# Feed-forward of a two-layer model on one core: when its first rows are turned, where the late rows are finished, and how the last chunk is closed

### What is the reference?

```python
x = x + tanh(g_xattn[0]) * mlstm(layernorm(x), ctx, ctx, ...)      # ends with a layernorm of each row of heads
...
def qat_lora_linear(x, W, b, A, B):
    Wq = fake_quant_weight(W)
    return einsum('bsi,oi->bso', x, Wq) + b + 2 * (x @ A.T) @ B.T
def ffn(h):
    h = qat_lora_linear(h, W_fc, b_fc, A_fc, B_fc)                 # 256 -> 1024, rank 16
    h = gelu(h)
    return qat_lora_linear(h, W_proj, b_proj, A_proj, B_proj)      # 1024 -> 256, rank 16
x = x + tanh(g_ffn[0]) * ffn(layernorm(x))
```

### What does the change do?

At the end of the mLSTM the transposes of the feed-forward's first chunk, and ACT's and DVE's rounding and splitting of it, are put ahead of the last two groups of the heads' values. At the start of the feed-forward DVE takes the statistics of chunk 1 first, and the late tiles' statistics, aggregates and normalisation are put between the splits of the first chunk's gelus; POOL's two computations of reciprocal roots change places, and the wait for the late tiles' addition moves into the loop. In the last chunk three of the four tiles are finished, turned and closed as a first part, and the fourth as a second.

```diff
@@ -687,10 +687,11 @@
                     if n > 0 and h == H - 1:
                         keep_outputs(n - 1, 3)
             for g in range(GROUPS):
+                if g == GROUPS // 2:
+                    for c in range(lora.KD):
+                        act.wait_ge(b_zt_done, c + 1)
+                        act.activation(lora.zt_hi[:, c, :], qk[:, c, :], ACT.Copy).then_inc(b_zt_hi_done, 1)
                 keep_outputs(B - 1, g)
-            for c in range(lora.KD):
-                act.wait_ge(b_zt_done, c + 1)
-                act.activation(lora.zt_hi[:, c, :], qk[:, c, :], ACT.Copy).then_inc(b_zt_hi_done, 1)
 
         @block.vector
         def _(dve):
@@ -767,10 +768,10 @@
                 if n >= 1:
                     normalise(n - 1)
                 one_more(n, 1)
-            normalise(B - 1)
             for c in range(lora.KD):
                 dve.wait_ge(b_zt_hi_done, c + 1)
                 dve.tensor_tensor(lora.zt_lo[:, c, :], qk[:, c, :], lora.zt_hi[:, c, :], ALU.subtract).then_inc(b_zt_lo_done, 1)
+            normalise(B - 1)
             dve.wait_ge(hp_read, B)
             dve.wait_ge(b_zt_lo_done, lora.KD)
             dve.wait_ge(b_z_done, BT)
@@ -827,14 +828,15 @@
                 pe.wait_ge(va_done, n + 1)
                 for g in range(GROUPS // 2):
                     values(n, g)
-            for g in range(GROUPS // 2, GROUPS):
-                values(B - 1, g)
-            turn_outputs(B - 1)
             pe.wait_ge(b_z_done, BT)
+            pe.wait_ge(c_done, (B - 1) * H + QUAD + PAIR)
             for c in range(lora.KD):
                 for t in range(BT):
                     mm = pe.transpose(qk[:, c, t * P:(t + 1) * P], lora.z[:, t, c * P:(c + 1) * P], ident[:])
                 mm.then_inc(b_zt_done, 1)
+            for g in range(GROUPS // 2, GROUPS):
+                values(B - 1, g)
+            turn_outputs(B - 1)
 
 
 
@@ -866,6 +868,7 @@
     HR = 3
     GR = 2
     EARLY = 5
+    LAST = T - 1
     HT = lora.late_hn.shape[1]
     with ExitStack() as ctx:
         def sb(name, shape, dt=F32):
@@ -930,9 +933,9 @@
                 act.wait_ge(low_done, n + 1)
                 act.activation(low[:], turned[:], ACT.Copy).then_inc(low_hi_done, 1)
 
-            def round_low2(n):
+            def round_low2(n, cols=slice(0, TOK)):
                 act.wait_ge(low2_turned, n + 1)
-                act.activation(low2[:], turned[:], ACT.Copy).then_inc(low2_hi_done, 1)
+                act.activation(low2[:, cols], turned[:, cols], ACT.Copy).then_inc(low2_hi_done, 1)
 
             def gelu(n, m):
                 act.wait_ge(hid_done, n * KF + m + 1)
@@ -957,7 +960,8 @@
                 if k == 3:
                     act.wait_ge(wc_scaled, 1)
                 act.activation(attn.w_hi[:, :, D * k:D * (k + 1)], w_raw[:, :, D * k:D * (k + 1)], ACT.Copy).then_inc(w_hi_done, 1)
-            round_low2(CHUNKS - 1)
+            round_low2(CHUNKS - 1, slice(0, LAST * P))
+            round_low2(CHUNKS, slice(LAST * P, TOK))
 
         @block.gpsimd
         def _(pool):
@@ -992,14 +996,14 @@
             pool.sem_inc(var_eps, 1)
             pool.sem_inc(rstd_done, 1)
             pool.memset(low2_rows[:], 0.0).then_inc(padded, 1)
-            late_rstds()
+            rstds(1)
             bias_x(0)
             pool.memset(attn.minus[:], -1.0).then_inc(minus_set, 1)
             pool.wait_ge(c_loaded[0], 16)
             pool.tensor_copy(attn.ct_hi[:], attn.c_raw[0][:]).then_inc(ct_hi_done, 1)
             pool.wait_ge(ct_hi_done, 1)
             pool.tensor_tensor(attn.ct_lo[:], attn.c_raw[0][:], attn.ct_hi[:], ALU.subtract).then_inc(ct_lo_done, 1)
-            rstds(1)
+            late_rstds()
             bias_x(1)
             late_update()
             with pool.Fori(1, CHUNKS - 1) as n:
@@ -1036,15 +1040,15 @@
                 dve.wait_ge(low_hi_done, n + 1)
                 dve.tensor_tensor(low[pair, :], turned[pair, :], low[pair, :], ALU.subtract).then_inc(low_lo_done, 1)
 
-            def keep_low2(n):
-                for t in range(T):
+            def keep_low2(n, some=range(T)):
+                for t in some:
                     dve.wait_ge(sums_done, n * T + t + 1)
                     dve.tensor_copy(low2_rows[:, t, 0:3 * G].rearrange("p (k g) -> p k g", k=3),
                                     y[t][:, D:WIDE].rearrange("p (k g) -> p k g", k=1).broadcast_to([P, 3, G])).then_inc(low2_kept, 1)
 
-            def split_low2(n):
+            def split_low2(n, cols=slice(0, TOK)):
                 dve.wait_ge(low2_hi_done, n + 1)
-                dve.tensor_tensor(low2[pair, :], turned[pair, :], low2[pair, :], ALU.subtract).then_inc(low2_lo_done, 1)
+                dve.tensor_tensor(low2[pair, cols], turned[pair, cols], low2[pair, cols], ALU.subtract).then_inc(low2_lo_done, 1)
 
             def split_gelu(n, m):
                 dve.wait_ge(gelu_hi, n * KF + m + 1)
@@ -1059,16 +1063,18 @@
                 dve.scalar_tensor_tensor(out=xs, in0=y[t][:, 0:D], scalar=lora.scale[:, 1:2], in1=xs,
                                          op0=ALU.mult, op1=ALU.add).then_inc(x_added, 1)
 
-            def late_stats():
-                for t in range(HT):
+            def late_stats(some):
+                for t in some:
                     dve.bn_stats(h_stats[:, t, :], lora.late_hn[:, t, :]).then_inc(h_stats_done, 1)
+
+            def late_aggregates():
                 for t in range(HT):
                     dve.wait_ge(h_stats_done, t + 1)
                     dve.bn_aggr(h_mv[:, t, :], h_stats[:, t, :]).then_inc(h_mv_done, 1)
 
-            def late_norm():
+            def late_norm(some):
                 dve.wait_ge(h_rstd_done, 1)
-                for t in range(HT):
+                for t in some:
                     hz = lora.late_hn[:, t, :]
                     dve.tensor_scalar(hz, hz, h_mv[:, t, 0:1], h_rstd[:, t:t + 1], ALU.subtract, ALU.mult).then_inc(h_normed, 1)
 
@@ -1096,17 +1102,22 @@
                 dve.sem_inc(done, T)
             for done in (zt_done, zt_hi_done, zt_lo_done):
                 dve.sem_inc(done, KD)
+            stat(1)
             split_low(0)
-            late_stats()
-            stat(1)
-            late_norm()
-            norm(1)
             for m in range(KF):
                 split_gelu(0, m)
-            dve.wait_ge(h_x_done, HT)
+                if m < 2:
+                    late_stats(range(2 * m, 2 * m + 2))
+                if m == 2:
+                    late_aggregates()
+                if m == 3:
+                    norm(1)
+                if m in (5, 6):
+                    late_norm(range(2 * (m - 5), 2 * (m - 5) + 2))
             dve.wait_ge(padded, 1)
             with dve.Fori(0, CHUNKS - 2) as n:
                 between(n, True)
+                dve.wait_ge(h_x_done, HT)
             between(CHUNKS - 2, False)
             dve.wait_ge(x_added, 2 * T)
             for j in range(attn.J):
@@ -1122,9 +1133,13 @@
             for j in range(attn.J):
                 dve.tensor_scalar(attn.z[:, j, :], x_all[:, j, :], a_mv[:, j, 0:1], a_rstd[:, j:j + 1],
                                   ALU.subtract, ALU.mult).then_inc(a_z_done, 1)
-            keep_low2(CHUNKS - 1)
-            split_low2(CHUNKS - 1)
-            for t in range(T):
+            keep_low2(CHUNKS - 1, range(LAST))
+            split_low2(CHUNKS - 1, slice(0, LAST * P))
+            keep_low2(CHUNKS - 1, range(LAST, T))
+            for t in range(2):
+                add_x(CHUNKS - 1, t)
+            split_low2(CHUNKS, slice(LAST * P, TOK))
+            for t in range(2, T):
                 add_x(CHUNKS - 1, t)
             dve.wait_ge(x_added, CHUNKS * T + T)
             dve.wait_ge(w_lo_done, 4)
@@ -1184,44 +1199,61 @@
                 pe.matmul(y[t][:, 0:WIDE], g_hi[:, m, cols], w2[:, m, :], start=(m == 0), stop=False)
                 return pe.matmul(y[t][:, 0:WIDE], g_lo[:, m, cols], w2[:, m, :], start=False, stop=(m == KF - 1))
 
-            def outputs(n, more):
-                if more:
-                    transpose_z(n + 1, 0)
+            def outputs(n):
+                transpose_z(n + 1, 0)
                 pe.wait_ge(gelu_lo, GR + n * KF + EARLY)
                 for t in range(T):
                     pe.wait_ge(x_added, n * T + t + 1)
                     for m in range(EARLY):
                         product(t, m)
-                if more:
-                    transpose_z(n + 1, 1)
+                transpose_z(n + 1, 1)
                 pe.wait_ge(gelu_lo, GR + n * KF + KF)
                 for t in range(T):
                     for m in range(EARLY, KF):
                         mm = product(t, m)
                     mm.then_inc(sums_done, 1)
-                    if more and t == 1:
+                    if t == 1:
                         lower(n + 1)
 
-            def turn_low2(n):
-                pe.wait_ge(low2_kept, n * T + T)
-                for t in range(T):
+            def outputs_last(n):
```

(33 more changed lines are left out.)

### What did one profiled run look like?

One profiled execution on the slowest core, in us unless ns is written; L12 is line 12 of the kernel. 1 busy time (PEld: TensorE's weight loads), 2 busy tenths in 40 slices (PEclk: granted clock), 3 DMA queues, 4 the chain that ended last, 5 costly groups with the idle time before them and its releaser, 6 DMA issues. The chain is left out here.

```text
span 1295.0 us, 28354 instructions
## 1 busy us (share of the span) xinstructions
PE 1149.4 (89%) x9384; PEld 968.5 (75%) x9385; DVE 885.4 (68%) x2036; ACT 705.5 (54%) x1579; POOL 425.8 (33%) x559
## 2 busy tenths in 40 slices
PE   4868887899995699999999868889899999997998
PEld 1336565798895466666666647889899999997998
DVE  5749996666663577777878726658666666764666
ACT  1369884546561266666666644336565555553553
POOL 1138884522202011110101001667123233232773
PEclk9969988899997599999999986889999999999999
DMA  9156541000005324343433206578355555553773
GB/s 323 52 194 219 196 164 50 1 0 0 0 0 97 73 65 109 73 111 81 94 93 76 51 3 220 205 244 282 118 189 163 167 166 167 161 178 121 251 234 109
DMA packets 97758, 165.12 MB, mean 128 GB/s; under 512 B 12231, under 2 KB 71899, under 8 KB 95355
## 3 DMA queue, kind: packets, MB, share of 16 engines
q1 hardware_dynamic: 87643, 136.11, 34.6%
q0 software_dynamic: 9264, 27.01, 6.7%
q10 hardware_dynamic: 752, 0.73, 0.2%
HBM read 104.07 MB, written 33.69 MB: 106 GB/s over the span
## 5 line engine op out<-in xcount | busy, mean ns | idle before, releaser
L1515 DVE TENSOR_REDUCE c_mx<-c_s 128x2 f32<-128x512 f32 x256 | 164.3, 684 | 74.5 <-PE c_s L1657 74.5
L1438 ACT ACTIVATE c_probs<-c_t 128x512 f32<-128x512 f32 x256 | 139.0, 595 | 8.5 <-PE c_t L1679 5.6
L2471 ACT ACTIVATE de_g_full<-de_hid,d_e_bias 128x256 f32<-128x256 f32 x156 | 77.4, 496 | 105.1 <-PE de_hid L34 105.1
L32 PE MATMUL de_hid<-de_zt_hi,d_e_hi 128*128 128x256 f32 x312 | 90.6, 290 | 1.4 <-DVE de_zt_lo L2495 1.4
L1376 POOL CAST c_ct_hi<-c_c_raw 128x512 fp32r<-128x512 f32 x15 | 9.2, 610 | 244.7 <-PE c_misc L34 244.7
L1657 PE MATMUL c_s<-c_kt,c_qt 48*128 48x256 f32 x512 | 65.0, 333 | 26.8 <-DVE c_mx L1515 26.8
L34 PE MATMUL de_y_ps<-d_w_hi,de_g_lo 128*128 x312 | 88.2, 283 | 0.0
L32 PE MATMUL de_y_ps<-d_w_hi,de_g_hi 128*128 x312 | 88.1, 282 | 0.0
L33 PE MATMUL de_y_ps<-d_w_lo,de_g_hi 128*128 x312 | 88.0, 282 | 0.0
L34 PE MATMUL de_hid<-de_zt_hi,d_e_lo 128*128 128x256 f32 x312 | 87.1, 279 | 0.0
L33 PE MATMUL de_hid<-de_zt_lo,d_e_hi 128*128 128x256 f32 x312 | 87.0, 279 | 0.0
(11 more groups left out here) (389 smaller groups left out, 3959.6 us busy)
## 6 DMA issues: line engine op xcount, KB each, us to landing
d_e_raw<-in_w SPq DMA_DIRECT2D x39, 514.0 KB, 4.1
a_mb<-a_maxima SPq DMA_DIRECT2D x16, 1024.0 KB, 7.7
d_z_in<-d_z_rows POOLq DMA_DIRECT2D x39, 256.0 KB, 3.9
d_y_rows<-de_ys SPq DMA_DIRECT2D x39, 256.0 KB, 2.2
c_kt<-c_k_hi SPq DMA_DIRECT2D x64, 128.0 KB, 3.1
c_qt<-c_q_hi SPq DMA_DIRECT2D x64, 128.0 KB, 3.3
d_zt_kept<-d_w_hi SPq DMA_DIRECT2D x32, 256.0 KB, 2.4
d_w_hi<-d_zt_kept SPq DMA_DIRECT2D x16, 512.0 KB, 4.4
```

What stands on the lines that cost most here:

```text
L32: tensor.matmul(out, lhs_hi, rhs_hi, start=start, stop=False)
L1438: act.activation(probs[h % PR][:], t_ps[k][:], ACT.Exp).then_inc(exp_done, 1)
L1515: dve.tensor_reduce(mx[n % 2][:, :, k, p:p + 1], s_ps[h % SB][:], AX.X, ALU.max).then_inc(max_done, 1)
L2471: act.activation(g_full[:, m, :], hid[m][:, 0:TOK], ACT.Gelu, bias=bias[u][:, m:m + 1]).then_inc(gelu_full, 1)
```

### How long did it take before?

| | |
|---|---|
| time, median of 3 runs | 1303.84 us (1300.1 to 1304.4) |
| the profiled execution | 1296.56 us, span 1295.0 us |
| PE busy in the span | 1149.4 us (89%) |
| DVE busy | 885.4 us (68%) |
| ACT busy | 705.5 us (54%) |
| POOL busy | 425.8 us (33%) |
| first matmul of the feed-forward | at 214.74 us |
| last addition to x of the feed-forward | 393.22 us, 1.66 us for four |
| first transpose of the attention | at 396.36 us |

### Did it help?

New time over old: 0.9903, so faster.

The changed kernel takes 1290.18 us (median of 4 runs, 1288.61 to 1291.05) where the kernel before takes 1304.01 (4 runs, 1300.1 to 1304.4): a ratio of 0.9903, 95% interval 0.9882 to 0.9924, or 12.6 us less (9.9 to 15.4); the two medians themselves lie 13.8 us apart. The profiled execution of after took 1289.79 us, its span is 1288.2 us.

A forecast was written before the change was run, and what follows sets the result against it. TensorE, gapless inside the feed-forward, was taken to bound the kernel, held up by other engines at its edges; 8 (start) + 1.1 (closing) + 0.1 (heads' end) = 9.2 us, from 1303.84 to 1294.6 us, between 1289.5 and 1300.0.

The forecast's parts named there:

- the step that carried the sum: Feed-forward's start: late work in pieces lets the first gelu split start about 222.6 instead of 229.07, gaining 8 us.
- allowance of 0.6 us for new short waits: Feed-forward's start: pieces put about 3 us between splits up to the fifth, so 0.6 us comes off 8.6.
- Slow matmuls behind the wait: Feed-forward's start: 13 matmuls behind TensorE's 5.97 us wait, 0.44 us apart instead of 0.23, cost about 2.7 us.
- way to be slower: First chunk: pieces hold up each split, TensorE waits before every block at 0.63 us; about 1308 us, slower 0.03.
- The closing in two parts: Feed-forward's end: three tiles closed under the last products shorten the remaining chain from 4.5 to about 3.4 us, gaining 1.1.
- The heads' end: End of the heads: transposes only change places with the last values; heads' normalising ends last, about 0.1 us earlier.

The follow-up runs named there:

- the second set: The changed kernel run again without an edit, beside the kernel before: 1291.39 us (6 runs) against 1301.44 (17 runs), ratio 0.9905.

### Why was the prediction right, and where its sizes were off?

The forecast was 1294.6 us, 9.2 less than before, in a range of 1289.5 to 1300.0. Measured were 1290.18 us; the range held it near its lower end.

**Main cause: the feed-forward's first gelu splits come in time.** This was the step that carried the sum, 8 us, and it holds. The forecast said that VectorE's block of work for the late tiles delays the first split of a gelu (full minus rounded, which frees one of the two gelu buffers), and that TensorE waits for it. In the kernel before, VectorE reached the first split at 229.07, 6.5 us after the first rounded gelu (ScalarE, from 221.85, 0.68 us). With two gelu buffers ScalarE stopped, and TensorE waited 5.97 us and then ran 13 matmuls 0.44 us apart instead of 0.23. In the changed kernel the split comes at once. From the feed-forward's first matmul to its second transposes of chunk 1 it takes 20.76 and 20.68 us in two traces, where it took 28.34: 7.6 us less. With the late tiles' work alone put back the stretch was 27.90 us and the kernel took 1298.72 us beside 1291.39 for the changed kernel in the same set of runs.

**What did it was not the pieces alone.** The forecast put the 8 us down to cutting the late work into pieces. With the work left in one block ahead of the splits, but GpSimd's roots in the best order and chunk 1's statistics and normalising first, the stretch was 23.29 us. So of the 7.2 us between the late work put back (27.90) and the changed kernel (20.7) about 4.6 come with the order and 2.6 with the pieces, when they are taken off in this sequence; the pieces without the order were not run. The order puts chunk 1's statistics (1.41 + 0.41 us) where VectorE stood idle, and takes away its wait of 3.3 us for chunk 1's root, of which 1.46 us come back as a wait for the late tiles' root: 3.6 us, as much as TensorE's wait falls, from 6.41 to 2.80 us. Behind those 2.80 us the matmuls ran at full clock, while behind 5.97 and 6.41 us they ran at 1.2 GHz. The allowance of 0.6 us for new short waits was near: one of 0.89 us, ahead of the second transposes.

**Slow matmuls behind the wait.** The forecast counted them as part of the wait's price, 2.7 us. That holds as a mechanism: the granted clock was 0.50 from 230.50 to 234.94 with the late work undone, behind a wait of 6.41 us, and 1.00 in the changed kernel from the fourth block on (225.96 to 232.20), which no such wait precedes. The forecast's way to be slower, a little wait before every block that keeps TensorE at 0.63 us, did not come: these 25 matmuls start 0.24 us apart. No row gives the 1308 us that the forecast put on it. The Trainium skill, "TensorE: Matmul & The Clock Gate", Part 1 (The HAM clock gate), says that the clock has these two levels and follows how busy TensorE has lately been; the traces agree, with granted clocks of 0.50 and 1.00 and 0.63 and 0.39 us for the same matmul.

**The closing in two parts.** The forecast let the chain from the last copy to the last addition fall from 4.5 to 3.4 us, a gain of 1.1. The gain is 1.2: from the second transposes to the attention 153.28 us before, 152.09 after, and 153.29 with the closing alone undone. The agreement is in part luck: the chain fell to 2.6 us, by 1.85, and the last copy came 0.66 us later than before, counted from the second transposes, a cost that the forecast did not have.

**The heads' end.** Forecast 0.1 us, since the transposes only change places with the last values. The traces show some 0.3 to 0.5 (12.81 us in one trace with the old order at full clock, 12.34 to 12.50 in four with the new at clocks of 0.89 to 0.95). The 2.0 us that the first two traces show there (14.34 and 12.34 us) are mostly the granted clock of that execution, since the changed kernel took 14.11 us for the same instructions in another trace at a clock of 0.81.

**What stays open.** The three stretches (7.6, 1.2 and 0.3 to 0.5 us) add up to 9.1 to 9.3 us, the forecast's 9.2 nearly term by term. The measured ratios say 12.6 us (9.9 to 15.4) and, once more, 12.4 (9.2 to 15.6); the medians of the second set differ by 10.05 us. So 1 to 3 us of these middle values are not located, though both intervals reach down to nearly the sum of the stretches. With the late work in one block it is the other way round: the stretches add up to some 6.7 us less than before, the medians differ by 4.4. No trace shows a gain outside the three stretches, but they could not show one of that size: from the attention to the end, in unchanged code, it takes between 897.46 and 902.90 us in seven traces, and the profiled execution of before (1296.56 us) lies 7.5 us under the median of its timed runs. That speaks for chance, but the runs do not settle whether the rest is chance in those stages or a real effect. The forecast used a trace whose execution was that much shorter than the timed median, and should have said so.

### What carries over to other kernels?

Where a stage begins, look for the first operation on which the whole pipeline turns (here the split that frees a gelu buffer) and ask what stands ahead of it in its engine's queue; work for later goes behind it or into its gaps, and the roots or constants that the block waits for go first on their own engine. Shortening a wait can pay twice, as the matmuls behind a long one can run slow (here behind 5.97 us, not behind 2.80). Judge an edge by its own stretch in several traces, at the same granted clock: here the stretch with the closing repeated within 0.1 us, while whole runs of one kernel spread over 2 to 10 us.

### What did the runs show of the hardware that was not expected?

- The wait and the clock are not in proportion: behind 2.80 us of waiting TensorE kept its full clock (1.00), behind 5.97 and 6.41 us it ran at 0.50 for 13 and some 11 matmuls. Behind the change of stages, with TensorE idle for 4.16 us, it also started at 0.50 in the changed kernel (219 to 223).
- The same instructions at the heads' end took 12.34 and 14.11 us in two executions of one kernel, at granted clocks of 0.95 and 0.81.
- VectorE's operations took longer while GpSimd worked: normalising four tiles took 3.06 us for the late tiles in before, while GpSimd added the bias to chunk 0 (221.31 to 224.27), and 1.38 us for chunk 1, the same operation on the same shapes, with GpSimd idle. A gelu split took 0.67 us with GpSimd idle (227.22 in after) and 1.22 us (234.01 in after) while GpSimd's additions ran. The Trainium skill, "SBUF — State Buffer", SBUF: two separate sides, says that the two engines share one pair of ports, which one of them holds for a whole instruction; a VectorE operation with two inputs in SBUF, as a split has, needs it beside a GpSimd operation that reads SBUF. The longer times agree with that, though no run here took GpSimd's work away to show it.
